# Expert rows weighted at eviction and scatter-added, one scatter at a time, into one sum in memory

**Trace summary.** How to read it: one execution, slowest core, us unless ns; L and a number is a source line. 1 busy time by engine, 2 the same in 40 slices (tenths; PEclk the granted TensorE clock), 3 DMA queues, 4 the chain that set the end, 5 groups by cost and what they waited for, 6 DMA issues and landing times.

```text
span 1298.9 us, 25829 instructions
## 1 busy us (share of the span) xinstructions
PE 983.4 (76%) x6234; PEld 719.7 (55%) x6265; DVE 868.3 (67%) x2737; ACT 443.9 (34%) x1187; POOL 597.3 (46%) x852
## 2 busy tenths in 40 slices
PE   3678588777777778875788888599999999997000
PEld 2455366555555555653566556377777777775000
DVE  4788588888888888875532223266666666665897
ACT  1465455555555555552111111122222222221000
POOL 5644354445545555421566666333333333333322
PEclk9798788888888999875889999799999999999555
DMA  3155421111111111200233333233333333333885
GB/s 99 65 189 178 107 70 70 70 66 70 66 54 59 70 70 70 104 10 25 79 133 132 136 134 126 88 107 107 107 107 107 105 106 103 105 107 99 286 276 188
DMA packets 89981, 137.85 MB, mean 106 GB/s; under 512 B 12330, under 2 KB 71853, under 8 KB 89606
## 3 DMA queue, kind: packets, MB, share of 16 engines
q1 hardware_dynamic: 72286, 97.08, 24.4%
q0 software_dynamic: 13056, 36.19, 7.5%
q10 hardware_dynamic: 4608, 4.20, 0.9%
HBM read 69.20 MB, written 68.22 MB: 106 GB/s over the span
## 4 chain that ended last, share of the span: by engine, by line
PE 42%; DVE 19%; issue 19%; POOL 12%; DMA 3%; ACT 3%; POOLq 1%; DVEq 0%; SPq 0%; ACTq 0%
PE ps_a L693 10%; POOL sorted_rows L966 8%; PE ps_qkv L684 7%; PE ps_score L684 7%; DVE ps_qkv L1097 6%; PE ps_a L596 5%; PE ps_c L562 3%; PE ps_kv L620 3%; PE ps_c L628 2%; DMA xt_in<-in_x_t 2%; PE ps_qkv L463 1%; POOL rstd L912 1%; PE ps_a L556 1%; ACT prob L782 1%; DVE attn L1128 1%
## 5 line engine op out<-in xcount | busy, mean ns | idle before, releaser
L980 POOL DMA_INDIRECT result_rows<-prod,result_row x144 | 137.6, 955 | 235.9 <-DVE prod L1381 223.9
L923 POOL TENSOR_TENSOR prod<-qk 128x256 f32<-128x256 f32 (+3 forms) x128 | 192.4, 1536 | 24.2 <-ACT qk L719 21.8
L966 POOL DMA_INDIRECT sorted_rows<-k_blk,pos_in x128 | 123.7, 967 | 60.9 <-issue 32.1
L693 PE MATMUL ps_a<-w,c_prob_t 88*128 x576 | 148.1, 379 | 0.6 <-DVE c_prob_t L1356 0.6
L719 ACT ACTIVATE k_blk<-ps_kv 128x256 f32<-128x256 f32 x176 | 67.6, 384 | 217.0 <-PE ps_kv L620 216.8
L693 PEld LDWEIGHTS ps_a<-w,c_prob_t 88*128 88x128 f32 x576 | 108.8, 189 | 39.4 <-issue 4.0
L910 POOL TENSOR_TENSOR veps<-mv,eps 128x1 f32<-128x1 f32 x64 | 12.2, 190 | 239.0 <-DVE mv L1143 219.3
L1356 DVE COPY c_prob_t<-ps_c 88x256 f32<-88x256 f32 (+1 forms) x176 | 82.6, 469 | 47.0 <-PE ps_c L628 45.5
L1097 DVE TENSOR_REDUCE ps_qkv<-prod 128x16 f32<-128x256 f32 (+3 forms) x128 | 98.7, 817 | 14.8 <-POOL prod L923 11.5
L620 PE MATMUL ps_kv<-ident,k_blk 128*128 128x128 f32 x352 | 70.9, 283 | 46.8 <-DMA k_blk<-x_rows 23.9
L684 PE MATMUL ps_qkv<-w,k_blk 128*128 x288 | 98.5, 465 | 0.0
(11 more groups left out here) (210 smaller groups left out, 2213.0 us busy)
## 6 DMA issues: line engine op xcount, KB each, us to landing
sorted_rows<-zeros SPq DMA_DIRECT2D x32, 594.0 KB, 3.1
k_blk<-sorted_rows SPq DMA_DIRECT2D x144, 132.0 KB
k_blk<-result_rows SPq DMA_DIRECT2D x32, 512.0 KB, 4.6
w<-in_w SPq DMA_DIRECT2D x3, 2816.0 KB
xt_in<-in_x_t SPq DMA_DIRECT2D x32, 128.0 KB, 2.4
ctx_in<-in_ctx_t SPq DMA_DIRECT2D x32, 128.0 KB, 2.4
x_in<-in_x SPq DMA_DIRECT2D x32, 128.0 KB, 2.1
x_rows<-x SPq DMA_DIRECT2D x32, 128.0 KB, 2.8
```

Of the source, the lines that this page charges most:

```text
L693: last = mm(ps_a[:, 0:DIM], hidden_t[:, (c - 1) % 2, j], w2[:, j, bass.ds(e_before * DIM, DIM)], start=(j == 0), stop=(j == 1))
L923: last = g.tensor_tensor(products(t, r), q[:, 4 * r:4 * r + 4].unsqueeze(2).broadcast_to(shape), k[:, 0:m].unsqueeze(1).broadcast_to(shape ...
L966: g.indirect_dma_start(out=sorted_dram, out_offset=bass.IndirectOffsetOnAxis(ap=pos_in[:, k, j:j + 1], axis=0), in_=row_in[:, k], in_offse ...
L980: g.indirect_dma_start(out=result_dram, out_offset=bass.IndirectOffsetOnAxis(ap=result_row[:, k:k + 1], axis=0), in_=down[:, k], in_offset ...
```

**Starting point.**

| what | value |
| --- | --- |
| time, median of 3 runs | 1299.71 us (1297.94 to 1301.17) |
| the profiled execution | 1300.6 us, span 1298.9 us |
| busy: TensorE matmul / VectorE / ScalarE / GpSimd | 983.4 / 868.3 / 443.9 / 597.3 us |
| HBM read / written | 69.20 / 68.22 MB |
| granted TensorE clock, mean | 0.886 |

**Task.**

```python
scores = jax.nn.softmax(xt @ Wg.T, axis=-1)                     # 16 experts
topi = jax.lax.top_k(masked, TOPK)[1]                           # 4 of 16, from the 2 best of 4 groups
weights = jnp.take_along_axis(scores, topi, axis=1) * ROUTE_SCALE
combine = jnp.zeros((T, E), xt.dtype).at[jnp.arange(T)[:, None], topi].add(weights)
h = jax.nn.silu(jnp.einsum('td,eid->eti', xt, W1)) * jnp.einsum('td,eid->eti', xt, W3)
expert_out = jnp.einsum('eti,edi->etd', h, W2)
y = jnp.einsum('etd,te->td', expert_out, combine)               # weighted sum of 4 experts per token
z = jax.nn.silu(xt @ Ws1.T) * (xt @ Ws3.T) @ Ws2.T              # shared experts
...
x = _layernorm(x + _L0_ffn_ref(x, ...), axis=-1)
```

**Change tried.** The gate is no longer applied in the final pass. Every sorted row now carries the four gates and its token's row number beside the four expert numbers. In the expert pass VectorE picks the gate that belongs to the tile's expert and multiplies it in as the product leaves PSUM; GpSimd's scatter adds the rows in memory (`compute_op=ALU.add`) to one table with a row for each token, which the shared pass has filled with the base rows. Since two tiles may hold rows of the same token, each scatter waits until the one before it has landed. The final pass loads this one table in nine pieces of up to four tokens per partition; VectorE takes mean and variance, GpSimd forms scale and shift, and ScalarE applies them.

```diff
-ROW = DIM + 2 * TOPK
+META = 2 * TOPK + 2
+ROW = DIM + META
 RING = 4
-SPARE_ROWS = RING * P
+SPARE_ROWS = P
+SUMS = 1
+FINAL_ROWS = (4,) * 7 + (2, 2)
...
-        result_dram = nc.dram_tensor("result_rows", (SPARE_ROWS + TOKENS * TOPK, DIM), F32).ap()
-        base_dram = nc.dram_tensor("base_rows", (TOKENS, DIM), F32).ap()
+        sum_dram = [nc.dram_tensor(f"sum_rows{k}", (SPARE_ROWS + TOKENS, DIM), F32).ap() for k in range(SUMS)]
...
# SyncE, shared pass
-                    sp.dma_start(base_dram[bass.ds((n - 1) * P, P), :], down[:, kb]).then_inc(base_stored[kb], 16)
+                    sp.dma_start(sum_dram[0][bass.ds((n - 1) * P + SPARE_ROWS, P), :], down[:, kb]).then_inc(base_stored[kb], 16)
...
# SyncE, final pass
-                sp.dma_start(base[:, k], base_dram[bass.ds(n * P, P), :]).then_inc(got_in[k], 16)
-                sp.dma_start(got[:, k].rearrange("p k d -> p (k d)"),
-                             result_dram[bass.ds(n * (P * TOPK) + SPARE_ROWS, P * TOPK), :]
-                             .rearrange("(p k) d -> p (k d)", k=TOPK)).then_inc(got_in[k], 16)
...
+            for n, (at, r) in enumerate(final_rows):
+                free(sp, S["fin_ready"], n - 3)
+                for m in range(SUMS):
+                    sp.dma_start(got[:, n % RING, m, 0:r].rearrange("p r d -> p (r d)"),
+                                 sum_dram[m][SPARE_ROWS + at:SPARE_ROWS + at + r * P, :].rearrange("(p r) d -> p (r d)", p=P))\
+                        .then_inc(got_in[n % RING], 16)
...
# ScalarE, final pass
+            for n, (at, r) in enumerate(final_rows):
+                act.wait_ge(S["fin_shift"], n + 1)
+                free(act, fin_stored[n % 2], n // 2 * 16)
+                for j in range(r):
+                    last = activate(fin[:, n % 2, j], got[:, n % RING, 0, j], ACT.Identity,
+                                    bias=fin_shift[:, n % 2, j:j + 1], scale=fin_rstd[:, n % 2, j:j + 1])
+                last.then_inc(S["fin_ready"], 1)
+                if n >= 1:
+                    store(n - 1)
+            store(len(final_rows) - 1)
...
# GpSimd, expert pass
-            def results(turn, c):
+            pool.wait_ge(S["sum_zeroed"], 16)
+            for k in range(RING):
+                pool.wait_ge(base_stored[k], 16 * (TILES // RING))
+
+            def results(turn, c, first):
                 n, k = turn * RING + c, c % RING
                 alone(pool, S["ex_dest"], n + 1, S["pool_waited"])
                 alone(pool, S["ex_down_sb"], n + 1, S["pool_waited"])
-                g.indirect_dma_start(out=result_dram, out_offset=bass.IndirectOffsetOnAxis(ap=result_row[:, k:k + 1], axis=0),
-                                     in_=down[:, k], in_offset=None).then_inc(ex_stored[k], 16)
+
+                if c >= SUMS or not first:
+                    alone(pool, ex_stored[(c - SUMS) % RING], (turn + (c - SUMS) // RING + 1) * 16, S["pool_waited"])
+                g.indirect_dma_start(out=sum_dram[c % SUMS], out_offset=bass.IndirectOffsetOnAxis(ap=sum_row[:, k:k + 1], axis=0),
+                                     in_=down[:, k], in_offset=None, compute_op=ALU.add).then_inc(ex_stored[k], 16)
...
# VectorE, expert pass
+                free(dve, ex_stored[c % RING], turn * 16)
+                v.tensor_scalar(sum_row[:, c % RING:c % RING + 1], row_in[:, c % RING, DIM + 2 * TOPK:DIM + 2 * TOPK + 1],
+                                spare_row[:], None, ALU.max).then_inc(S["ex_dest"], 1)
                 dve.wait_ge(S["ex_hit"], n * 2 + 1)
-                v.tensor_reduce(hit_row[:], hit[:], axis=X, op=ALU.add).then_inc(S["ex_hit"], 1)
-
+                v.tensor_reduce(hit_gate[:, c % 2:c % 2 + 1], hit[:], axis=X, op=ALU.add).then_inc(S["ex_hit"], 1)
+
+            def expert_out(n, c, turn):
                 dve.wait_ge(S["ex_hit"], n * 2 + 2)
...
                 dve.wait_ge(S["ex_down_mm"], n + 1)
                 free(dve, ex_stored[c % RING], turn * 16)
-                v.tensor_copy(down[:, c % RING], ps_a[:, 0:DIM]).then_inc(S["ex_down_sb"], 1)
+                v.tensor_scalar(down[:, c % RING], ps_a[:, 0:DIM], hit_gate[:, c % 2:c % 2 + 1], None, ALU.mult)\
+                    .then_inc(S["ex_down_sb"], 1)
...
# VectorE, final pass (the weighted sum and the norm of before are gone)
+            def fin_norm(n):
+                r, k = final_rows[n][1], n % RING
+                for j in range(r):
+                    last = v.bn_stats(fin_stats[:, n % 2, j], got[:, k, 0, j])
+                last.then_inc(S["fin_acc"], 1)
...
+                for j in range(r):
+                    last = v.bn_aggr(fin_mean[:, n % 2, j], fin_stats[:, n % 2, j])
+                last.then_inc(S["fin_mv"], 1)
```

More of the change, by code:

```diff
@@ L44 @@
 VW = HEAD_D + 1
-ROW = DIM + 2 * TOPK
+META = 2 * TOPK + 2
+ROW = DIM + META
 RING = 4
-SPARE_ROWS = RING * P
-ZERO_COLS = 1188
+SPARE_ROWS = P
+SUMS = 1
+ZERO_COLS = 1197
+FINAL_ROWS = (4,) * 7 + (2, 2)
 F32, BF16 = mybir.dt.float32, mybir.dt.bfloat16
@@ L208, in decoder @@
         top_idx = sb("top_idx", [P, 8], U32)
-        gates = sb("gates", [P, TILES, TOPK])
-        chosen = sb("chosen", [P, TILES, 2 * TOPK])
-        result_row_i = sb("result_row_i", [P, TILES, TOPK], I32)
+        chosen = sb("chosen", [P, TILES, META])
+        token_row_i = sb("token_row_i", [P, TILES, 2], I32)
         onehot = sb("onehot", [P, TILES, TOPK, EXPERTS], BF16)
@@ L222, in decoder @@
         hit = sb("hit", [P, TOPK])
[L223 to L226, removed]
+        hit_gate = sb("hit_gate", [P, 2])
+        sum_row = sb("sum_row", [P, RING], U32)
+        spare_row_i = sb("spare_row_i", [P, 1], I32)
+        spare_row = sb("spare_row", [P, 1])
+        fin_stats = sb("fin_stats", [P, 2, 4, 6])
+        fin_mean = sb("fin_mean", [P, 2, 4, 2])
+        fin_var = sb("fin_var", [P, 2, 4])
+        fin_rstd = sb("fin_rstd", [P, 2, 4])
+        fin_minus = sb("fin_minus", [P, 2, 4])
+        fin_shift = sb("fin_shift", [P, 2, 4])
         eid = sb("eid", [1, PAIR_TILES], I32)
@@ L251, in decoder @@
         hidden = flat_k[:, 2 * DIM + 2 * SHARED:2 * DIM + 4 * SHARED].rearrange("p (s w) -> p s w", s=2)
-        base, fin = (prod[:, 0, k * RING * DIM:(k + 1) * RING * DIM].rearrange("p (s d) -> p s d", d=DIM) for k in range(2))
-        got = k_blk[:].rearrange("p s k h m -> p (s k h m)").rearrange("p (s k d) -> p s k d", s=RING, k=TOPK)
-        acc = c_prob[:].rearrange("p (s d) -> p s d", d=DIM)
+        flat_w = w13[:].rearrange("p k n -> p (k n)")
+        got = flat_w[:, 0:SUMS * RING * 4 * DIM].rearrange("p (s m r d) -> p s m r d", s=RING, m=SUMS, d=DIM)
+        fin = flat_k.rearrange("p (s r d) -> p s r d", s=2, d=DIM)
         hidden_t = c_prob_t[0:HALF].rearrange("p (s j) n -> p s j n", s=2)
@@ L286, in decoder @@
             sh_down_mm sh_down_sb pos_staged ex_t_mm ex_t_sb ex_up_mm ex_silu ex_hidden ex_h_t_mm ex_h_t_sb
-            ex_down_mm ex_down_sb ex_dest ex_hit fin_sum fin_acc fin_mv fin_rstd fin_ready dve_waited
+            ex_down_mm ex_down_sb ex_dest ex_hit fin_acc fin_mv fin_step fin_shift fin_ready sum_zeroed dve_waited
             pe_waited pool_waited raw_filled""".split()
@@ L294, in decoder @@
         row_loaded = [sem(f"row_loaded{k}") for k in range(RING)]
+        final_rows = [(sum(FINAL_ROWS[:i]) * P, r) for i, r in enumerate(FINAL_ROWS)]
         sent = [sem(f"sent{k}") for k in range(RING)]
@@ L299, in decoder @@
         got_in = [sem(f"got_in{k}") for k in range(RING)]
-        fin_stored = [sem(f"fin_stored{k}") for k in range(RING)]
+        fin_stored = [sem(f"fin_stored{k}") for k in range(2)]
         HEAD_STEPS, LAST = 6, TILES + 4
@@ L381, in emit @@
                     sp.dma_start(fill[:, bass.ds(t.n * ZERO_COLS, ZERO_COLS)], zeros[:]).then_inc(S["zero_in"], 16)
+                if i == LOOP_END:
+                    sp.dma_start(sum_dram[0][0:SPARE_ROWS, :], zeros[:, 0:DIM]).then_inc(S["sum_zeroed"], 16)
                 if live(i, 3):
@@ L433, in _ @@
                 sp.wait_ge(ex_stored[k], 16 * (PAIR_TILES // RING))
-            def final_rows(turn, c):
-                n, k = turn * RING + c, c % RING
-                free(sp, S["fin_sum"], (n - 3) * TOPK)
-                sp.dma_start(base[:, k], base_dram[bass.ds(n * P, P), :]).then_inc(got_in[k], 16)
-                sp.dma_start(got[:, k].rearrange("p k d -> p (k d)"),
-                             result_dram[bass.ds(n * (P * TOPK) + SPARE_ROWS, P * TOPK), :]
-                             .rearrange("(p k) d -> p (k d)", k=TOPK)).then_inc(got_in[k], 16)
[L444 to L450, removed]
+            for n, (at, r) in enumerate(final_rows):
[4 more added lines that the diff above has]
+                        .then_inc(got_in[n % RING], 16)
+            for k in range(2):
+                sp.wait_ge(fin_stored[k], 16 * len(final_rows[k::2]))
         @block.tensor
@@ L839, in _, with store @@
             pass_over("ex", PAIR_TILES, INTER)
-            def store(turn, c):
```

(65 more changed lines are left out.)

**Outcome.** The kernel now needs 17.9% more time.

The changed kernel takes 1533.99 us (median of 4 runs, 1530.5 to 1536.02) against 1300.44 us for the kernel before (4 runs): a ratio of 1.179, 95% interval 1.1752 to 1.1828. The prediction's 1480 us, range 1385 to 1600, had the direction and held the time.

The account below looks back on a forecast made before the run. The prediction took the expert pass to be bound by chained scatter landings at 4.2 us per tile instead of TensorE's 2.49. 1299.7 - 62 (final pass) + 244 (expert pass) gave about 1482 us; predicted 1480, range 1385 to 1600.

Parts of the forecast that it names:

- That chain of landing and restart: Expert pass: each scatter waits for the previous landing; 4.2 us per tile instead of 2.49, 144 tiles, plus 244 us.
- The scatters before: Expert pass of the kernel before: its plain scatters overlap freely while TensorE sets 2.49 us per tile.
- The forecast's sum: Whole kernel: 1299.7 us, minus 62 in the final pass, plus 244 in the expert pass, about 1482 us.
- The final pass: Final pass: reads 4 MB instead of 20 MB; about 41 us instead of 103 at 246 GB/s, minus 62 us.
- The restart after a landing: Expert pass: GpSimd's next scatter begins 0.81 us after the event that released it.
- The way to the other side: Expert pass: accumulate free and 0.81 us mostly earlier preparation; 2.7 us per tile, kernel about 1266 us; faster 0.04.
- The accumulate's price: Expert pass: accumulating adds an estimated 1 us to each scatter's plain landing of 2.41 us; no row prices it.
- The prediction's reason: Expert pass: the accumulate must read the sum's rows before it writes, estimated at 1 us per scatter.
- TensorE's clock: Expert pass: TensorE, no longer dense, might get half its clock, 2.49 us becoming at most 5 per tile; 1597 us.

**Why the prediction was right in its range, and which terms were mis-sized.**

**The main cause of the slower kernel**, and the one that the prediction named, is that each of the 144 accumulating scatters of the expert pass waits until the one before has landed, that is, until its data are in memory and its semaphore shows it. That chain of landing and restart takes 4.58 us per tile, against TensorE's 2.49 us of work, and the expert pass grew from 361 to 660 us. With two tables in turn, so that each scatter waits only for the landing two before it, the same scatters with the same addition gave 1241.44 us instead of 1533.99. With plain scatters the wait for the one before still took 3.27 us per tile. So it is the wait that takes the pass out of TensorE's hands; the addition then sets how long each step of the chain is.

**How the 234 us come about.** Three steps lead from the kernel before (1299.8 us beside these runs) to the changed one. Adding only the wait, with plain scatters and the old final pass, took 1409.52 us in one run: plus 110. Taking the rest of the change but the addition in memory took 1343.44 us: minus 66. Putting the addition in took 1533.99 us: plus 191. The pass's pace went from 2.52 us per tile by first and last start to 3.27, stayed at 3.27, and went to 4.58.

**The scatters before: a misreading without cost.** The prediction said that the plain scatters of the kernel before overlap freely. They start 2.49 us apart in the median, and the last of them, the only one whose landing that trace shows, landed 2.41 us after its start, as the plain ones under the wait do in the median. By these numbers one has landed just before the next begins. A plain landing alone fits into TensorE's tile, and it is the 0.8 us of restart that lifts the plain chain above 2.49 us. The forecast's sum counted landing and restart and was not touched by this.

**The final pass: nearly right in size, in part by luck.** The prediction took 62 us off, by pricing the 8.4 MB still read and stored at the old pass's 246 GB/s. The second of the three steps gives 66 us, and the stretch in the trace went from 103 to 37 us, at 227 GB/s. But the traces do not show bytes at a rate as what sets either pass. In the kernel before, VectorE was busy 84 of the 103 us and waited for loads in only two places, the first load above all (us in total, times, longest):

```profile
DVE c_prob L1415 <- DMA k_blk<-result_rows: 7.9, 2, 7.7
```

After that VectorE's own work, the weighted sum above all, took nearly all of the time there. This work went together with the bytes, and no run parts the two. In the changed kernel no engine is busy for more than 17 of 37 us, and six links of the chain of waits, 20 us together, are stores whose buffer must be free again, two buffers in all. Three of them:

```profile
1504.85 5.20 DMA out_rows<-k_blk
...
1510.25 2.63 DMA out_rows<-k_blk
...
1513.07 4.44 DMA out_rows<-k_blk
```

**The restart after a landing: right.** The prediction read 0.81 us, in the trace before, from the event that releases GpSimd to the next scatter's start; the event there was VectorE's. After a landing it is much the same: a median of 0.80 us with plain scatters under the wait, 0.79 with accumulating ones. The way to the other side, that most of this is preparation done before the wait and the kernel gets faster, did not occur.

**The accumulate's price: the step that was mis-sized.** The prediction called it an estimate, 1 us more per landing, since no row had it; that it came so near owes something to luck. Between the plain and the accumulating scatters under the same wait the median landing rose from 2.41 to 3.78 us, so 1.4 us. Of this 0.6 us lie on GpSimd, whose instruction for 128 rows went from 0.96 to 1.55 us, and 0.8 us behind it. The queue's lines, of the changed kernel and then of the one with plain scatters under the same wait (packets, MB, time as a share of 16 engines' span), show more packets and more time in the transfer too:

```profile
q0 software_dynamic: 26880, 36.32, 14.0%
```

```profile
q0 software_dynamic: 13056, 36.32, 7.5%
```

The same bytes are counted (both lines hold the sorting pass's scatters as well), in 26880 packets instead of 13056. The packets' time is 14.0% of 1533.2 us against 7.5% of 1345.0: 214.6 against 100.9 us, 0.8 us more per accumulating scatter. The prediction's reason, that the sum's rows must be read first, shows in no count: the profile has 52.57 MB read from HBM in both kernels. Why the transfer takes longer stays open. At the predicted 4.2 us per tile the sum gave 1482 us; 4.58 us are 0.38 us times 144, 55 us, more. Less the final pass's 4 us, that is the 52 us by which the time lies above the sum.

**TensorE's clock: a fear that had no part in the time.** The prediction let the upper end of its range, 5 us per tile, also come from TensorE's clock at half. The granted clock did fall, from 1.00 to a mean of 0.86 in the expert pass, after TensorE had begun to stand idle in every tile. Two tiles of the changed kernel, the first at full clock, the second partly at the lower level (1.2 instead of 2.4 GHz), in the columns PE, PEld, DVE, ACT, POOL busy, granted clock, DMA share and GB/s:

```profile
1133.10:1137.60 4.50, 2.66 (x13) 1.81 (x13) 1.48 (x7) 0.95 (x3) 1.54 (x1) 1.00 0.36 59
1142.40:1146.80 4.40, 4.25 (x12) 2.62 (x10) 1.42 (x7) 0.43 (x2) 1.45 (x1) 0.61 0.38 61
```

TensorE is busy 2.66 us in the one and 4.25 us in the other, yet the scatters bounding them start at 1133.09 and 1137.66, and at 1142.30 and 1146.86: 4.57 and 4.56 us. The same holds over the whole pass. Of the 143 steps, 49 with products at a granted clock below 0.75 (0.62 in the mean) took 4.58 us in the mean, with TensorE busy 4.40 us, and 89 at 0.95 or more took 4.58 us too, with TensorE busy 2.81. The slower products still fit into the wait, if barely.

**Landing as latency.** The Trainium skill, in "DMA: Bandwidth & Descriptors", section "Anatomy of one DMA — SWDGE (gpsimd) path", has a GpSimd-issued transfer take about 2.0 us plus its bytes over 436 GB/s, and puts most of the fixed part into waiting for the receipt of the write. For 128 KB that is an estimate of 2.3 us from the Trainium skill's figures; the plain scatter's median of 2.41 us is near it. The accumulating scatter's 3.78 us do not fit that formula, and here the measurement decides. That most of an accumulating landing does not go with the rows is borne out: with 64 rows instead of 128 in each scatter the median landing was still 3.12 us, and a tile took 3.95 of 4.58 us. How much of it is the receipt, no run here shows. The same section of the Trainium skill calls the making of descriptors small. The instruction that issues an accumulating scatter held GpSimd for 1.55 us here, 41% of its landing, and still 1.40 us for 64 rows; how much of that is the making of descriptors the traces do not part.

**What to carry to other kernels.**

Before scatters into one table are made to wait for each other, set landing plus restart of one scatter against the time of one tile: here 3.2 us even for plain writes, 4.6 us with addition, against 2.5 us of work, times 144. What a later pass saves, 66 us here, did not make up for a latency paid once per tile. Where a wait on the landing is needed for correctness, widen its distance rather than drop it: with two tables in turn the same scatters kept up with TensorE again, at 2.53 us per tile, though a complete kernel must then also fill and read the second table, which was not tried.

**What was not expected of the hardware.**

- An indirect scatter that adds in memory held GpSimd 1.55 us for 128 rows of 1 KB, a plain one 0.96 us, and still 1.40 us for 64 rows.
- Its queue carried 144 packets per scatter instead of 48 (26880 and 13056 packets in all, of which the 128 plain scatters of the sorting have 6144), with the same bytes counted.
- A lower granted clock of TensorE, 0.62 in the mean over 49 tiles, stayed without effect on the pace: these tiles took 4.58 us like the 89 near full clock, because the chain of landings left 4.58 us for 2.81 us of products at full clock.
